# A decoder layer with a selective scan: the attention's place in each step on TensorE, and the maximum's on VectorE

**Trace summary.** One profiled execution on the slowest core, in us unless ns is written; L12 is line 12 of the kernel. 1 busy time (PEld: TensorE's weight loads), 2 busy tenths in 40 slices (PEclk: granted clock), 3 DMA queues, 4 the chain that ended last, 5 costly groups with the idle time before them and its releaser, 6 DMA issues. The chain is left out here.

```text
span 1272.4 us, 21984 instructions
## 1 busy us (share of the span) xinstructions
PE 1097.0 (86%) x6888; PEld 717.5 (56%) x6888; DVE 1023.1 (80%) x1391; ACT 910.1 (72%) x1934; POOL 903.5 (71%) x728
## 2 busy tenths in 40 slices
PE   5588789899989998899999989998999977748785
PEld 2265466566656665566666666666666645424343
DVE  3499799978997998589969996999698955227898
ACT  4467568867886788579867886788687844546685
POOL 2599898978897889588978897889797801002364
PEclk9789899999999999899999999999999988968998
DMA  6300210050005000500040004000400241000012
GB/s 192 150 1 1 108 68 5 10 191 10 10 10 192 10 10 9 192 11 10 9 174 27 9 10 174 10 9 9 175 11 9 80 128 31 13 25 1 1 50 83
DMA packets 50368, 70.85 MB, mean 56 GB/s; under 512 B 13008, under 2 KB 41040, under 8 KB 46160
## 3 DMA queue, kind: packets, MB, share of 16 engines
q1 hardware_dynamic: 50256, 69.47, 15.7%
HBM read 56.58 MB, written 8.65 MB: 51 GB/s over the span
## 5 line engine op out<-in xcount | busy, mean ns | idle before, releaser
L655 POOL TENSOR_TENSOR u<-v,Bb 128x512 f32<-128x512 f32 x512 | 651.3, 1293 | 132.5 <-DVE he L1127 86.2
L1127 DVE TENSOR_TENSOR_SCAN he<-banks,u 128x512 f32<-128x512 f32 x512 | 606.6, 1209 | 63.5 <-ACT banks L853 42.5
L853 ACT ACTIVATE banks<-dt,A 128x508 f32<-128x508 f32 x512 | 351.5, 697 | 80.8 <-DVE he L1127 73.7
L1454 PEld LDWEIGHTS banks<-identf,he 128*128 128x128 f32 x2048 | 234.1, 142 | 80.0 <-issue 66.5
L1454 PE MATMUL banks<-identf,he 128*128 128x128 f32 x2048 | 266.0, 276 | 10.6 <-DVE he L1127 7.1
L877 ACT ACTIVATE Pr<-banks,nmax 128x128 f32<-128x128 f32 x512 | 146.5, 377 | 61.8 <-DVE nmax L1161 61.7
L1446 PE MATMUL banks<-xg,w_dt 128*128 128x512 f32 x256 | 126.6, 640 | 20.4 <-POOL xg L636 9.8
L883 ACT COPY PT<-banks 128x512 f32<-128x512 f32 x128 | 75.7, 591 | 36.7 <-PE banks L1528 36.7
L636 POOL TENSOR_TENSOR xg<-zz,sg 128x1024 f32<-128x1024 f32 x32 | 75.6, 2362 | 33.7 <-ACT sg L808 26.4
L682 POOL TENSOR_SCALAR x<-x1b,mv,rs 128x256 f32<-128x256 f32 x32 | 39.2, 1224 | 82.7 <-ACT rs L863 82.7
L1446 PEld LDWEIGHTS banks<-xg,w_dt 128*128 128x128 f32 x256 | 49.4, 203 | 80.5 <-issue 68.4
(11 more groups left out here) (155 smaller groups left out, 1619.7 us busy)
## 6 DMA issues: line engine op xcount, KB each, us to landing
Bb<-b_rows SPq DMA_DIRECT2D x32, 1024.0 KB, 7.2
KB<-kT SPq DMA_DIRECT2D x512, 8.0 KB, 1.8
xT<-in_xT SPq DMA_DIRECT2D x8, 512.0 KB, 3.8
ctxT<-in_ctxT SPq DMA_DIRECT2D x8, 512.0 KB, 5.9
xres<-in_x SPq DMA_DIRECT2D x8, 512.0 KB, 8.1
x_rows<-x SPq DMA_DIRECT2D x32, 128.0 KB, 1.9
Bb<-x_rows SPq DMA_DIRECT2D x8, 512.0 KB, 7.2
xg<-in_w SPq DMA_DIRECT2D x2, 1024.0 KB, 7.0
```

The lines of the kernel that those rows point to most:

```text
L655: nc.gpsimd.tensor_tensor(u[:, n % 4, :], v[:, c % 2, :], Bb[:, n, :], ALU.mult).then_inc(u_done, 1)
L853: nc.scalar.activation(dA[n % 2][:, :].rearrange("p (b l) -> p b l", b=B)[:, :, 1:], dt[:, c % 2, :].rearrange("p (b l) -> p b l", b=B)[:, ...
L1127: nc.vector.tensor_tensor_scan(he[:, n % 8, :], dA[n % 2][:, :], u[:, n % 4, :], 0.0, ALU.mult, ALU.add)\
L1454: ins = mm(ysum[:, b * L:b * L + L], he[:, state, b * L:b * L + L], identf[:, :], is_transpose=True, start=False, stop=last and b == B - 1)
```

**Timings so far.**

| | us |
|---|---|
| median of 3 runs | 1276.02 |
| the profiled execution, its own time | 1274.23 |
| its span in the profile | 1272.4 |
| TensorE matmul busy | 1097.0 (86%) |
| VectorE busy | 1023.1 (80%) |
| ScalarE busy | 910.1 (72%) |
| GpSimd busy | 903.5 (71%) |

**Computes.**

```python
x_ssm, res = split(x @ W_in.T)
x_ssm = silu(causal_conv(x_ssm) + b_conv)          # 512 channels, 4 taps
dt = softplus(x_ssm @ W_dt.T + b_dt)
h = exp(dt * A) * h + dt * B * x_ssm               # 16 states per channel, along the tokens
y = (h.sum(states) + D * x_ssm) * silu(res)
x = layernorm(x + y @ W_out.T)
scores = (x @ w_q + b_q) @ (ctx @ w_k + b_k).T / 4 # 16 heads of 16, causal
attn = softmax(where(causal, scores, -1e9))
x = layernorm(x + (attn @ (ctx @ w_v + b_v)) @ w_o + b_o)
x = layernorm(x + ffn_uint8_int8(x))               # needs the maximum over all of x first
```

**Patch.** On TensorE a step began with second halves of projections and the sums and then came to the turning back of y and the attention's pieces; now it begins with the turning back and the attention, then second halves, then sums. On VectorE the attention's maximum was taken behind the step's scan; now a function of its own takes it ahead of the scan.

```diff
@@ VectorE
-                if n in MAXIMA:
-                    m = MAXIMA.index(n)
-                    dve.wait_ge(s_full, KM * i + m + 1)
-                    nc.vector.tensor_reduce(nmax[:, m, :], both_scores, AX.X, ALU.max, negate=True).then_inc(max_done, 1)
...
+            def maxima(a, b, n):
+                i = B * a.t + b
+                if n in MAXIMA:
+                    m = MAXIMA.index(n)
+                    dve.wait_ge(s_full, KM * i + m + 1)
+                    nc.vector.tensor_reduce(nmax[:, m, :], both_scores, AX.X, ALU.max, negate=True).then_inc(max_done, 1)
+
             def step(t, has_next, has_prev, has_tail):
                 for p in range(SLOTS):
                     c, n = divmod(p, NS)
+                    for at in att_pieces(t, p, has_prev, has_tail):
+                        maxima(*at)
                     scan(t, c, n, has_prev)
...
                 for at in last_att_pieces(p):
+                    maxima(*at)
                     attention(*at)
@@ TensorE
                 for p in range(SLOTS):
                     c, n = divmod(p, NS)
+                    if has_prev and p in YT_AT:
+                        turn_back(t.prev(), YT_AT[p])
+                    for at in att_pieces(t, p, has_prev, has_tail):
+                        attention(*at, t, has_next)
                     for chunk in range(C):
                         if p == DT_AT[chunk] + 1 and (chunk or has_next):
                             dt_proj(t if chunk else t.next(), chunk, 1)
...
                         if at == n:
                             add_state(t, c, state)
-                    if has_prev and p in YT_AT:
-                        turn_back(t.prev(), YT_AT[p])
-                    for at in att_pieces(t, p, has_prev, has_tail):
-                        attention(*at, t, has_next)
```

**Effect.** Change in run time: +6.6%.

The kernel after the change took 1358.77 us (median of 4 runs, 1357.35 to 1363.47) against 1275.32 us before: a ratio of 1.066, with a 95% interval of 1.064 to 1.068, or 83 us more. The profiled execution took 1357.35 us, with a span of 1355.1 us.

What follows compares the result with a forecast made beforehand. TensorE was taken as nearest to a limit, VectorE's added waits as mostly inside its slack. Of at most 31 us more output-product waiting a fifth, 6 us, stays on 1275.32 us: 1282 us, range 1257 to 1306.

Steps and rivals of the forecast that it cites:

- its 6 us: TensorE, attention's output product: a fifth of at most 31 us of added waiting stays, 6 us.
- The predicted growth of the output product's wait: TensorE, attention: half of 16 sums come behind the product; about 0.96 us more, four per tile, eight tiles, 31 us at most.
- Busy 120.7 of 128 us: Main loop: TensorE is nearest to a limit, and its idle 7.3 us are about all a new order can win.
- at most 77 us in all: VectorE ahead of the scan: 1.2 us of sitting at up to 64 maxima, at most 77 us idle.
- its slack of some 115 us: VectorE over the loop: slack of 15.6 us in 128, some 115 us, holds most of the idle time at maxima.
- the scan would end 2.4 us later: VectorE, place read in the rows: maximum ahead, the scan ends some 2.4 us later, the maximum runs when it does now.
- The way to the faster side: ScalarE's 20.1 us wait for transposed exponentials shortens; if a third of TensorE's idle goes too, the kernel ends at about 1258 us.

Runs made afterwards that it cites:

- TensorE's half alone: The kernel before, with turning back and attention moved to the head of TensorE's step and the maximum left behind the scan: 1274.46 us, 1.000 of before.
- VectorE's half alone: The kernel after, with TensorE's order put back, so only the maximum stands ahead of the scan: 1346.67 us, 1.055 of before.

**Why the prediction was wrong.**

The forecast was 1282 us (1257 to 1306), slower by 6; the kernel took 1358.77 us, slower by 83. The forecast of "slower" came true by luck: its 6 us were all TensorE's, and TensorE's new order alone cost nothing.

The main cause is VectorE's wait for the scores. With the maximum ahead of the scan, VectorE's list stands still in front of the scan until TensorE has finished the scores, and the scan, for which ScalarE and GpSimd wait, stands behind it. Two runs show it from both sides. With the whole change kept, but the maximum taken over constant rows so that VectorE waits for no scores, the kernel took 1271.49 us, 0.998 of before. With nothing changed but that VectorE waits for the scores ahead of the scan, it took 1330.45 us, 57 us more than before, where the whole change costs 83.

Step by step:

- *TensorE is the nearest to a limit, and its new order wins or costs little (6 us in the sum).* It cost nothing: TensorE's half alone gave 1274.46 us, a ratio of 1.000 (0.999 to 1.001). The predicted growth of the output product's wait came smaller than said, 9.1 us in six tiles (14.1 against 5.0) where 0.96 us at four places of each tile, 23 us, was the bound, and all of it was given back. "Busy 120.7 of 128 us" was too strong a ground, though. The Trainium skill (Perfetto Trace Analysis, Identifying the Most-Contended Engine) calls matmul busy time no good measure of how near TensorE is to its limit and takes, beside the floating-point rate, the weight loads' busy share instead; here that was 81.03 of 128 us in the stretch that showed 120.73 of matmul. No run here settles which of the two was nearer to TensorE's limit.
- *Most scores end no sooner, so VectorE sits about 1.2 us at a maximum, at most 77 us in all.* The amount came true for the whole change: the waits went from 16.8 to 87.0 us, by 70.2 us, and in one tile of the kernel after five of eight are 1.08 to 1.25 us long, two 2.39 and 2.49. The bound itself did not hold: with TensorE's order put back and only the maximum moved, the waits were 111.3 us on the page, 94.5 more than before.
- *A wait of VectorE costs only where its slack runs out or TensorE starves behind it, and most of this one falls inside its slack of some 115 us.* This is the step that failed: the sum had nothing for VectorE's wait, and the wait alone cost 57 us. The prediction saw that the scan would end 2.4 us later, but did not follow the engines that wait for the scan. In the whole change the slack took up next to nothing. From 192 to 960 us VectorE was idle 99.0 of 768 us before (768 less 669.03 busy) and 153.5 after (768 less 614.53): 54.5 us more. Its waits for scores in that stretch went from 4.7 to 61.9 us, 57.2 more. So the other idle time stayed, at 94.3 and 91.6 us. It changed its make-up: waits for decays fell from 36.4 to 20.3 us, while those for the layer norms' statistics and for sums grew, together from 21.8 to 42.2. These inputs come from engines that themselves wait for VectorE: at one place of the kernel after, a maximum waited 2.39 us for scores, ScalarE's decay then 2.09 and GpSimd's input 1.86 us for the late scan. TensorE did starve behind VectorE too: its turning back of y waited 46.5 us for the attention's quotient in the same stretch (4.6 before).
- *The same slack, with the wait added alone and TensorE's order as before.* Here it took up a third: from 192 to 960 us VectorE waited 73.9 us for scores, 69.2 more than before, and was idle 145.5 us in all (768 less 622.49 busy), 46.5 more. Why the slack takes up less of it in the whole change is not shown.
- *The way to the faster side, shorter waits of ScalarE for maxima and for transposed exponentials.* Both became shorter, and it brought nothing. With TensorE's half alone the second fell from 20.1 to 2.5 us and the first from 22.5 to 15.7 in 512 us, and the kernel took 1274.46 us, as before.

The 26 us between the wait alone (57) and the whole change (83) are explained in part only. VectorE's half alone, with the maximum itself ahead of the scan, took 1346.67 us, 16 us more than the wait alone; TensorE's order on top of it brings another 12, though alone it costs nothing. Part of this can be a loop: the attention's quotient stands behind the maximum and the scan on VectorE, and TensorE's turning back of y, now at the head of its step, waits for it (56.9 us on the page after). With the quotient moved ahead of the maximum this wait is gone and the kernel took 1340.36 us, so the move wins 18 us net. Without VectorE's wait for scores these parts cost nothing, as the run over constant rows shows. The granted clock is a second candidate, tested by no run: it was 0.939 to 0.947 in the runs of the whole change and 0.952 to 0.960 in those of the kernel before, and the four runs of VectorE's half alone took 1341.38 and 1342.54 us at 0.958 and 0.957, but 1350.80 and 1356.90 us at 0.948 and 0.942, a spread as large as the 16 or the 12 us. The 57 us of the wait alone are clear of it, as those runs had 0.954 to 0.963.

The Trainium skill (Trainium Architecture — The Big Picture, Inside one NeuronCore) says that each engine has an instruction stream of its own and that engines synchronize only through semaphores. The traces agree: one wait in VectorE's stream, without any new work, cost 57 us.

**What to carry to other kernels.**

An operation moved ahead in an engine's list takes its wait along, and everything behind it in the list waits too; before such a move, read from the timeline when the operation's input is ready against when its new place comes up. Here, at one place read in the kernel before, the scores ended 0.05 us before the maximum's old place and 1.2 us after its new one, so the old place hid the wait under the scan.

Idle time of an engine is not by itself a reserve for a new wait. Ask first who waits for the operation that will be held up, and whether this engine's other waits are for those same engines. Here 70.2 us more of waiting for scores came with 83 us more time in the whole change, and 80.2 us more with 57 us where the wait was added alone, on an engine that had been idle 99.0 of 768 us.

**What was not expected of the hardware.**

The turn of the loop itself. The loop's body holds two tiles and runs twice, so it turns once. On VectorE's timeline of the kernel before, the first scan behind the turn stands 5.33 us without a releaser that the profile shows (the row merges four scans):

```profile
529.77 4.78 DVE L1127 TENSOR_TENSOR_SCAN he<-banks,u 128x512 f32<-128x512 f32 x4 [5.33 <-issue]
```

It shows in the length of the tiles: in the kernel before, from one maximum to the same one of the next tile it is 133.1 us where the turn lies between (471.24 to 604.38) and 126.6 us where it does not (604.38 to 730.93). In the kernel after it is 143.8 and 139.7 us. So the turn's tile is 6.6 us longer than its neighbour before and 4.0 after; both kernels pay it, and it explains none of the 83 us.
